# Expert layer in 320 tiles of 128 slots instead of 192 tiles of 256, each tile with its own load of weights

### Which function is being tuned?

```python
x = hidden_states.reshape(-1, D)                      # 4096 x 256
scores = softmax(x @ gate_w.T)                        # 64 experts
topk_w, topk_ids = top_k(scores, 8)
topk_w = topk_w / (topk_w.sum(-1, keepdims=True) + 1e-20)
sort_idx = argsort(topk_ids.reshape(-1))              # 32768 token-expert pairs, by expert
sorted_tokens = x[sort_idx // 8]
g = ragged_dot(sorted_tokens, swapaxes(w_gate, 1, 2), group_sizes)   # 256 -> 192
u = ragged_dot(sorted_tokens, swapaxes(w_up, 1, 2), group_sizes)
h = silu(g) * u
out = ragged_dot(h, swapaxes(w_down, 1, 2), group_sizes)             # 192 -> 256
y = (unsort(out).reshape(4096, 8, 256) * topk_w[..., None]).sum(1)
```

### What does the change do?

A tile holds 128 slots. 320 tiles suffice for any split, and each loads its expert's weights, so an expert's weights are loaded once per 128 slots. The rings of weights, rows and results all have eight places. One gather and one scatter per tile take the place of two each; gate and up are matmuls of 128 columns instead of 256; down is two matmuls of 256 columns instead of four. The loops over tiles of SyncE, VectorE and TensorE, which were hardware loops, are written out. The lists of tiles are three blocks of 128 instead of two.

```diff
-SLOT_TILE = 256
+SLOT_TILE = 128
 SLOT_TILES = (T * TOPK + EXPERTS * (SLOT_TILE - 1)) // SLOT_TILE
-SLOT_TILES += -SLOT_TILES % 4
+SLOT_TILES += -SLOT_TILES % 8
+TILE_BLOCKS = -(-SLOT_TILES // P)
...
-                    for a in range(2):
+                    for a in range(TILE_BLOCKS):
                         t, e, here, valid = [te[:, a, n:n + 1] for n in range(4)]
...
-    RING, ROW_RING = 4, 8
+    RING = 8
...
-                with sp.Fori(0, SLOT_TILES // RING) as four:
-                    for v in range(RING):
-                        t = four * RING + v
-                        e = sp.value_load(te_row[0:1, ds(t, 1)], min_val=0, max_val=EXPERTS - 1)
-                        sp.wait_ge(y_ready, t + 1)
+                for t in range(SLOT_TILES):
+                    v = t % RING
+                    e = sp.value_load(te_row[0:1, t:t + 1], min_val=0, max_val=EXPERTS - 1)
+                    if t >= RING:
+                        sp.wait_ge(y_ready, t - RING + 1)
+                    sp.dma_start(w_gu[:, v, :], w["gate_up"][ds(e, 1)].rearrange("o p n -> p (o n)")).then_inc(w_loaded[v], 16)
+                    sp.dma_start(w_dn[64:P, v, :], w["down"][ds(e, 1)].rearrange("o p n -> p (o n)")).then_inc(w_loaded[v], 16)
...
                 def load_rows(t):
-                    if t >= ROW_RING:
-                        pool.wait_ge(x_ready, t - ROW_RING + 5)
-                    for a in range(2):
-                        pool.indirect_dma_start(out=rows[:, t % ROW_RING, a, :], out_offset=None, in_=xn_dram,
...
+                    if t >= RING:
+                        pool.wait_ge(x_ready, t - RING + 1)
+                    pool.indirect_dma_start(out=rows[:, t % RING, :], out_offset=None, in_=xn_dram,
+                                            in_offset=bass.IndirectOffsetOnAxis(from_row[:, t:t + 1], 0)
+                                            ).then_inc(rows_loaded[t % RING], 16)
 
                 def store_y(t):
+                    pool.wait_ge(y_copied, t + 1)
+                    pool.indirect_dma_start(out=yt_dram, out_offset=bass.IndirectOffsetOnAxis(to_row[:, t:t + 1], 0),
+                                            in_=y[:, t % RING, :], in_offset=None, bounds_check=T * TOPK - 1,
+                                            oob_is_err=False).then_inc(y_stored[t % RING], 16)
...
+                for t in range(SLOT_TILES + RING + 2):
+                    if t < SLOT_TILES:
+                        load_rows(t)
+                    if t >= RING + 2:
+                        store_y(t - RING - 2)
...
+                def gate_up(t):
+                    u, v = t % 2, t % RING
...
+                    for m in range(3):
+                        for k in range(KD):
+                            at = k * GU + m * P
+                            mm = pe.matmul(ps_h[:, u, m * P:(m + 1) * P], w_gu[:, v, at:at + P], x_k[:, u, k, :],
+                                           start=(k == 0), stop=(k == KD - 1))
+                    mm.then_inc(gu_ready, 1)
+
+                def down(t):
...
+                    pe.matmul(ps_y[:, u, 0:D], h_a[:, u, :], w_gu[:, v, KD * GU:KD * GU + D], start=True, stop=False)
+                    pe.matmul(ps_y[:, u, 0:D], h_b[:, u, :], w_dn[:, v, :], start=False, stop=True).then_inc(y_ready, 1)
...
+                for t in range(SLOT_TILES + 2):
+                    if t < SLOT_TILES:
+                        turn(t)
+                    if 1 <= t <= SLOT_TILES:
+                        gate_up(t - 1)
+                    if t >= 2:
+                        down(t - 2)
```

More of the change, by code:

```diff
@@ L34 @@
 EXPERTS, TOPK, FF = 64, 8, 192
-SLOT_TILE = 256
+SLOT_TILE = 128
 SLOT_TILES = (T * TOPK + EXPERTS * (SLOT_TILE - 1)) // SLOT_TILE
-SLOT_TILES += -SLOT_TILES % 4
-SLOT_ROWS = EXPERTS * T + SLOT_TILE
+SLOT_TILES += -SLOT_TILES % 8
+TILE_BLOCKS = -(-SLOT_TILES // P)
+SLOT_ROWS = EXPERTS * T + 2 * SLOT_TILE
 DI, NS, TAPS = 512, 16, 4
@@ L426, in attention @@
         count_i = s_.sb("count_i", [P, 2, EXPERTS], I32)
-        te = s_.sb("te", [P, 2, 4])
-        te_i = s_.sb("te_i", [P, 2], I32)
+        te = s_.sb("te", [P, TILE_BLOCKS, 4])
+        te_i = s_.sb("te_i", [P, TILE_BLOCKS], I32)
         w_v = s_.sb("w_v", [P, KD, D])
@@ L611, in _ @@
                 sp.wait_ge(list_ready, 1)
-                for a in range(2):
+                for a in range(TILE_BLOCKS):
                     sp.dma_start(tile_expert[0, a * P:(a + 1) * P].rearrange("(p o) -> p o", o=1), te_i[:, a:a + 1]
                                  ).then_inc(list_stored, 16)
-                sp.wait_ge(list_stored, 32)
+                sp.wait_ge(list_stored, 16 * TILE_BLOCKS)
                 sp.wait_ge(rows_stored, 16 * NCH)
@@ L1144, in experts @@
     GU = 3 * P
-    RING, ROW_RING = 4, 8
-    assert SLOT_TILES % ROW_RING == 0
+    RING = 8
     with Stage(nc, "exp") as s:
-        te_row = s.sb("te_row", [1, 2 * P], I32)
+        te_row = s.sb("te_row", [1, TILE_BLOCKS * P], I32)
         ident = s.sb("ident", [P, P])
@@ L1151, in experts @@
         w_dn = s.sb("w_dn", [P, RING, D])
[L1152 to L1166, removed]
+        rows = s.sb("rows", [P, RING, D])
+        x_k = s.sb("x_k", [P, 2, KD, P])
+        act_a = s.sb("act_a", [P, 2, P])
+        act_b = s.sb("act_b", [P, 2, P])
+        h_a = s.sb("h_a", [P, 2, P])
+        h_b = s.sb("h_b", [P, 2, P])
+        y = s.sb("y", [P, RING, D])
+        meta = s.sb("meta", [P, TILE_BLOCKS, P, 2])
+        to_row = s.sb("to_row", [P, TILE_BLOCKS * P], I32)
+        from_row = s.sb("from_row", [P, TILE_BLOCKS * P], I32)
+        weight = s.sb("weight", [P, TILE_BLOCKS * P])
+        ps_x = s.ps("ps_x", [P, 2, CH])
+        ps_h = s.ps("ps_h", [P, 2, CH])
+        ps_y = s.ps("ps_y", [P, 2, CH])
         te_loaded = s.sem("te_loaded")
-        sp_passed = s.sem("sp_passed")
         w_loaded = [s.sem(f"w_loaded{v}") for v in range(RING)]
-        rows_loaded = [s.sem(f"rows_loaded{v}") for v in range(ROW_RING)]
+        rows_loaded = [s.sem(f"rows_loaded{v}") for v in range(RING)]
         turned = s.sem("turned")
@@ L1182, in experts @@
         ids_ready = s.sem("ids_ready")
[L1185 to L1243, removed]
         with s.block() as block:
@@ L1250, in _ @@
                 sp.wait_ge(te_loaded, 32)
-                with sp.Fori(0, SLOT_TILES // RING) as four:
-                    for v in range(RING):
-                        t = four * RING + v
-                        e = sp.value_load(te_row[0:1, ds(t, 1)], min_val=0, max_val=EXPERTS - 1)
-                        sp.wait_ge(y_ready, t + 1)
-                        sp.nop().then_inc(sp_passed, 1)
-                        sp.dma_start(w_gu[:, v, :], w["gate_up"][ds(e, 1)].rearrange("o p n -> p (o n)")).then_inc(w_loaded[v], 16)
-                        sp.dma_start(w_dn[64:P, v, :], w["down"][ds(e, 1)].rearrange("o p n -> p (o n)")).then_inc(w_loaded[v], 16)
+                for t in range(SLOT_TILES):
[5 more added lines that the diff above has]
+                    sp.dma_start(w_dn[64:P, v, :], w["down"][ds(e, 1)].rearrange("o p n -> p (o n)")).then_inc(w_loaded[v], 16)
             @block.gpsimd
@@ L1262, in load_rows @@
                 def load_rows(t):
-                    if t >= ROW_RING:
-                        pool.wait_ge(x_ready, t - ROW_RING + 5)
-                    for a in range(2):
-                        pool.indirect_dma_start(out=rows[:, t % ROW_RING, a, :], out_offset=None, in_=xn_dram,
-                                                in_offset=bass.IndirectOffsetOnAxis(from_row[:, a, t:t + 1], 0)
-                                                ).then_inc(rows_loaded[t % ROW_RING], 16)
-                def store_y(t):
[L1272 to L1276, removed]
+                    if t >= RING:
+                        pool.wait_ge(x_ready, t - RING + 1)
@@ L1278, in _ @@
                 by_tile = meta_dram.rearrange("(r n) c -> r (n c)", n=SLOT_TILE)
-                for h in range(2):
-                    pool.indirect_dma_start(out=meta[:, h].rearrange("p n c -> p (n c)"), out_offset=None, in_=by_tile,
-                                            in_offset=bass.IndirectOffsetOnAxis(tile_row[:, h:h + 1], 0)).then_inc(meta_loaded, 16)
+                for b in range(TILE_BLOCKS):
+                    pool.indirect_dma_start(out=meta[:, b].rearrange("p n c -> p (n c)"), out_offset=None, in_=by_tile,
+                                            in_offset=bass.IndirectOffsetOnAxis(tile_row[:, b:b + 1], 0)).then_inc(meta_loaded, 16)
@@ L1282, in _ @@
                 pool.wait_ge(ids_ready, 3)
-                for t in range(SLOT_TILES + 10):
+                for t in range(SLOT_TILES + RING + 2):
                     if t < SLOT_TILES:
                         load_rows(t)
-                    if t >= 10:
-                        store_y(t - 10)
+                    if t >= RING + 2:
+                        store_y(t - RING - 2)
                 for v in range(RING):
```

(122 more changed lines are left out.)

### What did one profiled run look like?

The page is one execution under the profiler, slowest core; times in us unless marked ns, Lnnn a source line. Parts: engine busy times, 40 slices in busy tenths (PEclk is TensorE's granted clock), DMA queues, the critical chain, the costliest instruction groups (busy, mean ns, idle before and its releaser), DMA issues. The chain is left out here.

```text
span 4827.5 us, 57867 instructions
## 1 busy us (share of the span) xinstructions
PE 4043.3 (84%) x18600; PEld 1994.1 (41%) x18600; DVE 3027.0 (63%) x3375; ACT 2270.6 (47%) x4503; POOL 2420.3 (50%) x2782
## 2 busy tenths in 40 slices
PE   8799999999999998199999999455577777776789
PEld 2343333333333332088787777222223333332333
DVE  5577878888788885232223222365399999999422
ACT  4477777777777777032222222122344444443111
POOL 2435455343231230477777777654277777776000
PEclk9899999999999999599999999777789899998789
DMA  5533222222211211166666666432111111111000
GB/s 199 153 100 77 60 76 73 59 62 52 77 45 47 76 43 25 53 204 208 203 207 209 206 196 167 139 123 96 50 41 44 42 42 42 43 43 42 6 26 22
DMA packets 214987, 443.30 MB, mean 92 GB/s; under 512 B 48489, under 2 KB 105727, under 8 KB 208532
## 3 DMA queue, kind: packets, MB, share of 16 engines
q1 hardware_dynamic: 164948, 322.27, 21.9%
q0 software_dynamic: 49824, 118.36, 8.9%
HBM read 344.22 MB, written 112.99 MB: 95 GB/s over the span
## 5 line engine op out<-in xcount | busy, mean ns | idle before, releaser
L763 DVE TENSOR_REDUCE attn_part_max<-attn_score_q 128x2 f32<-128x1024 f32 (+1 forms) x1152 | 1297.6, 1161 | 304.2 <-PE attn_score_q L1006 204.1
L905 ACT ACTIVATE attn_prob<-attn_score 128x512 f32<-128x512 f32 (+3 forms) x2304 | 1158.3, 566 | 392.3 <-PE attn_score L1044 388.1
L1044 PE MATMUL attn_score<-attn_q_rows,attn_k_rows 99*128 99x512 bf16 (+3 forms) x2304 | 744.6, 364 | 4.1 <-ACT attn_prob L905 4.1
L1946 POOL TENSOR_TENSOR mb_gain<-mb_dtx,mb_b_row 128x2048 f32<-128x2048 f32 x128 | 579.3, 4526 | 273.3 <-DVE mb_h L1992 242.9
L1992 DVE TENSOR_TENSOR_SCAN mb_h<-mb_decay,mb_last,mb_gain 128x512 f32<-128x512 f32 x512 | 617.5, 1265 | 71.7 <-POOL mb_gain L1946 28.6
L1062 PE MATMUL attn_acc<-attn_prob,attn_v_all 128*32 128x512 f32 (+3 forms) x4608 | 623.9, 569 | 4.9 <-DVE attn_part_max L763 4.1
L1876 ACT ACTIVATE mb_decay<-mb_dt,mb_a_col 128x512 f32<-128x512 f32 x512 | 350.1, 687 | 420.9 <-DVE mb_h L1992 418.2
L1006 PE MATMUL attn_score_q<-attn_k_rows,attn_q_rows 96*128 96x512 bf16 x1792 | 534.7, 379 | 11.9 <-DVE attn_v_all L754 6.2
L1804 PE MATMUL mb_ps_y<-mb_ch,mb_ident 128*128 128x512 f32 x1024 | 537.9, 675 | 2.2 <-DVE mb_ch L2000 2.2
L1241 DVE TENSOR_TENSOR exp_h_a<-exp_act_a,exp_ps_a 128x256 f32<-128x256 f32 x192 | 80.9, 421 | 673.5 <-ACT exp_act_b L1221 666.2
L1044 PEld LDWEIGHTS attn_score<-attn_q_rows,attn_k_rows 99*128 99x128 bf16 x2304 | 216.2, 96 | 649.1 <-ACT attn_prob L905 415.2
(11 more groups left out here) (260 smaller groups left out, 5361.9 us busy)
## 6 DMA issues: line engine op xcount, KB each, us to landing
exp_w_gu<-in_gate_up SPq DMA_DIRECT2D x192, 512.0 KB
csin_got<-y_rows POOLq DMA_DIRECT2D x32, 1024.0 KB
mb_b_row<-b_rows SPq DMA_DIRECT2D x128, 256.0 KB
num_rows<-attn_acc_sb SPq DMA_DIRECT2D x128, 128.0 KB
attn_half<-num_rows SPq DMA_DIRECT2D x32, 512.0 KB, 4.6
qk_rows<-qkv_part SPq DMA_DIRECT2D x32, 384.0 KB
attn_q_rows<-qk_rows SPq DMA_DIRECT2D x128, 96.0 KB
attn_k_rows<-qk_rows SPq DMA_DIRECT2D x16, 768.0 KB
```

The lines of the kernel that those rows point to most:

```text
L763: dve.tensor_reduce(part_max[:, p % PART_RING, 2 * a:2 * a + 2, q:q + 1], score_q[:, item % 2, :, 0:width], AX_X, ALU.max).then_inc(max_ta ...
L905: act.activation(prob[:, s % 2, r, lo:CH], score[:, item % 3, lo:CH], ACT.Exp, scale=DH ** -0.5).then_inc(score_taken, 1)
L1044: pe.matmul(score[:, item % 3, lo:CH], k_rows[0:ROWS + 3, k0:k0 + P], q_rows[0:ROWS + 3, p % Q_RING, lo:CH], start=True, stop=True).then_i ...
L1946: pool.tensor_tensor(gain[:, g % 2], dtx[:, c % 2], b_row[:, g % RING, :].unsqueeze(1).to_broadcast([P, KI, CH]), ALU.mult).then_inc(gain_ ...
```

### How fast was the old version?

| | before |
|---|---|
| time, median of 3 (lowest to highest) | 4827.73 us (4826.36 to 4829.32) |
| profiled execution: its own time, span of the trace | 4829.42 us, 4827.5 us |
| mean granted TensorE clock | 0.927 |
| busy: TensorE matmul / weight load | 84% / 41% |
| busy: VectorE / ScalarE / GpSimd | 63% / 47% / 50% |
| DMA | 443.30 MB, mean 92 GB/s |

### What happened to the run time?

Change in run time: -3.5%.

| | before | after |
|---|---|---|
| time, median (lowest to highest) | 4828.52 us (4826.36 to 4831.01) | 4660.91 us (4656.65 to 4662.15) |
| ratio, 95% interval | | 0.9651 (0.9634 to 0.9668) |
| span of the trace | 4827.5 us | 4660.4 us |
| first gather of the expert stage to first load of the next stage | 2049.11 to 3059.37: 1010.3 us | 2051.82 to 2895.20: 843.4 us |

The change makes the program 168 us faster by the medians and 167.1 us by the spans; 166.9 us of that lie in the expert stage. The first gather starts 2.7 us later, behind a tile list with a third block, and what follows the stage is 2.9 us shorter.

The account below looks back on a forecast made before the run. The prediction took GpSimd to pace the old expert stage and full DMA engines the new one, at 2.75 us a tile. 4827.7 - 1000 + 880 + 3 = 4711 us, with a range of 4655 to 4820 us.

Parts of the forecast that it names:

- GpSimd's own 833 us: Expert stage after: 640 indirect DMAs in place of 768, two a tile at 2.60 us, for 320 tiles.
- That GpSimd and not TensorE paces the stage before: Old expert stage: four indirect DMAs 1.30 us apart make 5.21 us a tile, 1000 us for 192 tiles.
- Two DMAs a tile, 2.60 us, after: New expert stage: GpSimd issues two indirect DMAs a tile, 2.60 us, or 833 us for 320 tiles.
- TensorE at 2.4 us a tile, just below: New expert stage: transposes, gate and up, and down take TensorE 2.4 us a tile, 768 us, just below GpSimd.
- The DMA engines as the limit, 2.63 us a tile, and 2.75 because full engines seldom stay full: New expert stage: weights and rows fill the DMA engines for 2.63 us a tile; 2.75 taken, 880 us.
- 0.92 us a tile: New expert stage: DMA engines' time for gathers and scatters, some 230 rows a tile instead of 427.
- The margin for crowding: New expert stage: 2.63 us a tile raised to 2.75, as full DMA engines seldom stay full.
- The deeper rings loosen a wait: Expert stage: deeper rings loosen the wait of results for their scatters; no size given.
- About 3 us outside the stage for the third block of the list: Outside the expert stage: the tile list's third block costs about 3 us.
- The way to the other side, DMA queues that disturb each other or a stalled instruction fetch, 4886 us: Expert stage: either trouble makes 3.3 us a tile, stage 1056 us, program 4886; slower by over 0.2% at 0.14.

### Why the prediction held, and where its sum was off

The main cause: the expert stage is paced by GpSimd, which starts one indirect DMA every 1.30 us (0.97 to 1.02 us of its own time and a gap of 0.30), for tiles of 256 and of 128 slots alike. The change cuts those DMAs from 768 to 640. 128 x 1.30 = 166 us, and the stage became 166.9 us shorter, the program 4660.91 us instead of 4828.52, ratio 0.9651 (0.9634 to 0.9668). Forecast was 4711 us with a range of 4655 to 4820. The direction and the engine that paces the old kernel were right. What paces the new one was not: the forecast took the DMA engines, at 2.75 us a tile, and it is still GpSimd, at 2.59. The time fell inside the range, 6 us from its lower end; GpSimd's own 833 us, put into the same sum, would have given 4664 us.

**That GpSimd and not TensorE paces the stage before.** Right. TensorE was busy 95% of the stage and GpSimd 77%. Yet with both gathers of each 256-slot tile handed to SyncE, which loaded them in plain order and not each expert's own, the old kernel took 4753.76 us beside 4835.60 unchanged, 82 us less, with TensorE busy 500 of 500 us. Two things made the busy shares mislead. An indirect DMA keeps GpSimd from the next for 0.30 us more than is counted. And TensorE did 8.6% more instructions in 500 us once it no longer waited for rows, though its share had been 96%.

The Trainium skill, DMA: Bandwidth & Descriptors, section "Issuing engines are not separate DMA queues", says that all engines' DMAs run on the same 16 DMA engines, and that issuing from several engines saves only the issuing engine's time, usually small beside the transfer. The trace agrees with the first half: the share of busy DMA engines stayed near where it was, 0.69 after the gathers were handed to SyncE and 0.66 before. In this stage the issuing engine's time was not small: 1.30 us for each indirect DMA, where a scatter of that run took a median of 3.3 us from issue to landing, and it paced the stage.

**Two DMAs a tile, 2.60 us, after.** Right. The gathers start 2.60 us apart, 2.59 in the mean. A run that adds DMAs shows it from the other side: with each gather of 128 rows split into two of 64, the new kernel took 5022.56 us in its single run, 362 us more, at 3.74 us a tile. The cost is one for each DMA: 0.91 us for 64 rows, 0.97 for 128.

**TensorE at 2.4 us a tile, just below.** Right. Undisturbed tiles take 2.42 us, so a 128-column float32 instruction with its own weight load does keep the 0.11 us pace that the forecast read from the old kernel's transposes. With the gathers handed to SyncE, again in plain order, the new kernel ran at that pace, 2.42 us a tile and 4610.3 us.

**The DMA engines as the limit, 2.63 us a tile, and 2.75 because full engines seldom stay full.** This is the step that failed, and it accounts for the error: (2.75 - 2.59) x 320 = 51 us, where the forecast was 50 us too high. Some 13 us of it are the 2.63 and 38 us the margin. The 2.63 was too high because rows were: 0.92 us a tile, scaled from the old kernel's 1.70 for 256 slots, where 0.76 was measured, so that in the middle of the stage the engines had 2.48 us of work a tile. The margin for crowding had no row behind it, and no run shows such a loss. With half of the gate and up weights left out of the loads the share of busy DMA engines fell from 0.97 to 0.74 and the time stayed, 4659.06 us. With rows loaded by SyncE the engines went to a share of 1.01 and 348 GB/s and TensorE did not wait. The engines came close only near the stage's end, where TensorE's weight loads waited 4.6 us for weights at a share of 0.99; without these waits, in the run with half of the weights, nothing was gained. The eight-deep ring of weights may be what hides the engines' delays; that depth was not varied in the new kernel, so this reason is argued, not shown.

**The deeper rings loosen a wait.** True and worth almost nothing. In the old kernel ScalarE waited 547.5 us of 800 for scatters. With the rings of weights and results eight deep and nothing else changed the wait was gone and the old kernel took 4825.80 us beside 4832.45, ratio 0.9985 (0.9975 to 0.9994): that wait was off the path.

**About 3 us outside the stage for the third block of the list.** Right in size, as the first gather starts 2.7 us later. The part behind the stage was 2.9 us shorter, which the forecast didn't have and no run explains.

**The way to the other side, DMA queues that disturb each other or a stalled instruction fetch, 4886 us.** Did not come about. GpSimd kept 2.59 us a tile with the DMA engines at 0.97, TensorE's pauses there end with gathered rows, GpSimd's product, and the instruction queues took 0.6% of the engines' time.

### What carries over to other kernels?

Count the issues of indirect DMAs and multiply by their start-to-start time before asking which engine is busiest: here an engine at 77% whose instructions followed each other with a fixed gap was at its limit, and one at 95% was waiting for it. Here more traffic (511.31 MB instead of 443.30 MB) and more tiles were cheaper, because what was scarce was a fixed cost for each indirect DMA and the DMA engines stood at 66%. Smaller tiles paid because padding shrank (40960 slots instead of 49152) while the number of issues for each slot stayed the same. They pay only until the next engine, here TensorE 0.17 us a tile below, takes over.

### What did the runs show of the hardware?

An indirect DMA costs GpSimd nearly the same for half the rows: 0.91 us for 64, 0.97 for 128, with a gap of 0.30 to 0.31 us before the next. The Trainium skill, DMA: Bandwidth & Descriptors, section "Anatomy of one DMA — SWDGE (gpsimd) path", calls the generation of descriptors small and variable and says that many can be emitted before more of them cost more. By that, the trace agrees on the small increment, 0.06 us for 64 more rows; the base of about 0.9 us set this stage's time.

The DMA engines' time for a gathered or scattered row is not one price. It was 1.70 us / 462 = 3.7 ns of all engines in the old kernel (473 KB of row traffic a tile by the queue's 72.83 MB over 154 tiles) and 0.76 us / 243 = 3.1 ns in the new one (57.53 MB over 231.5 tiles). Fuller engines are not the reason for most of the fall: with half of the gate and up weights left out of the new kernel, at a share of 0.74, it was still 3.3 ns (30.4% of 500 us for 47.87 MB over 193 tiles). Rows cost more where tiles hold more padding: from 2800 to 2850 us of the new kernel the row traffic took 36.7% of the engines for 3.09 MB, 6.1 ns a row, and an indirect DMA moved 79 KB on average instead of 124. Whether the gathers of padding rows or the skipped rows of the scatters cost that was not tested.

In the middle of the stage, with loads issued up to eight tiles ahead, a share of 0.97 to 1.01 at 328 to 348 GB/s was no limit to TensorE or GpSimd. The share alone doesn't say what is moved: 0.99 went with 262 GB/s near the stage's end, and there TensorE did wait for weights.
